# A decoder layer on eight cores: the next magnitudes ahead of the second norm's statistics, and dummy products in two more steps

**Profile.** How to read it: one execution, slowest core, us unless ns; L and a number is a source line. 1 busy time by engine, 2 the same in 40 slices (tenths; PEclk the granted TensorE clock), 3 DMA queues, 4 the chain that set the end, 5 groups by cost and what they waited for, 6 DMA issues and landing times.

```text
span 260.0 us, 4739 instructions; the slowest of 8 cores (256.9 to 260.0 us)
## 1 busy us (share of the span) xinstructions
PE 207.4 (80%) x1592; PEld 116.2 (45%) x1592; DVE 214.6 (83%) x419; ACT 153.6 (59%) x371; POOL 138.2 (53%) x137
## 2 busy tenths in 40 slices
PE   0156685894988889898898898999989889698963
PEld 0034544462455673554554644465434344244431
DVE  3596999999969998598998967768757999999671
ACT  1357269797388563877897886787632234243330
POOL 4633328356355332245556555485652788887740
PEclk9999999998559999999999999999999999999989
DMA  6999966464929522983333232202110000101003
GB/s 135 298 227 338 174 122 128 118 168 81 217 73 225 90 40 43 119 225 83 82 81 82 66 99 64 61 20 24 21 22 20 0 0 4 40 0 40 3 0 81
DMA packets 41239, 24.16 MB, mean 93 GB/s; under 512 B 26624, under 2 KB 34816, under 8 KB 41216
## 3 DMA queue, kind: packets, MB, share of 16 engines
q1 hardware_dynamic: 41136, 23.73, 41.6%
q10 hardware_dynamic: 80, 0.13, 0.1%
HBM read 16.52 MB, written 1.05 MB: 68 GB/s over the span
## 4 chain that ended last, share of the span: by engine, by line
DVE 38%; PE 24%; issue 11%; POOL 9%; ACT 7%; DMA 6%; SPq 3%; POOLq 1%; DVEq 0%; ACTq 0%
DMA w_raw<-in_w_up_dram 6%; DVE nmx L743 4%; PE psum L1243 4%; PE psum L1303 4%; DVE top L792 3%; DVE w_grid L875 3%; PE psum L1261 3%; POOL w_y L557 3%; DVE w_y L866 3%; DVE d_y L726 3%; POOL iq L601 2%; DVE inter L819 2%; DVE w_top L663 2%; PE psum L1231 2%; POOL inter L601 2%
## 5 line engine op out<-in xcount | busy, mean ns | idle before, releaser
L557 POOL TENSOR_TENSOR w_y<-w_raw,w_r 128x1024 f32<-128x1024 f32 x16 | 30.6, 1911 | 26.1 <-DVE w_r L673 26.1
L1028 ACT ACTIVATE p<-psum,nmx 128x512 f32<-128x512 f32 (+3 forms) x64 | 33.4, 534 | 13.1 <-DVE nmx L743 13.1
L743 DVE TENSOR_REDUCE nmx<-psum 128x2 f32<-128x1024 f32 (+3 forms) x32 | 26.1, 817 | 14.3 <-PE psum L1247 14.3
L1325 PE MATMUL psum<-w_gu,xq_t 128*128 128x512 bf16 x128 | 30.1, 379 | 0.8 <-ACT xq_t L1069 0.8
L1224 PE MATMUL psum<-w_abs,ident_b 128*128 128x512 bf16 x32 | 13.4, 511 | 21.7 <-ACT w_abs L963 21.7
L963 ACT ACTIVATE w_abs<-w_y 128x1024 bf16<-128x1024 f32 x16 | 16.8, 1049 | 21.3 <-POOL w_y L557 21.3
L585 POOL TENSOR_SCALAR d_grid<-d_grid 128x512 bf16<-128x512 bf16 x16 | 9.8, 613 | 35.4 <-DVE d_grid L734 35.4
L1243 PE MATMUL psum<-k_sb,q_sb 32*128 32x512 f32 (+3 forms) x128 | 25.9, 480 | 0.3 <-DVE w_grid L875 0.3
L663 DVE TENSOR_REDUCE w_top<-w_raw 128x32 f32<-128x1024 f32 x16 | 19.4, 1214 | 7.6 <-DMA w_raw<-in_w_up_dram 7.5
L1261 PE MATMUL psum<-ident,p 128*128 128x128 f32 x160 | 23.3, 276 | 2.7 <-DVE pt L755 2.4
L1077 ACT ACTIVATE silu<-psum 128x512 f32<-128x512 f32 x16 | 9.6, 597 | 23.0 <-PE psum L1325 23.0
(11 more groups left out here) (108 smaller groups left out, 498.0 us busy)
## 6 DMA issues: line engine op xcount, KB each, us to landing
w_raw<-in_w_gate_dram SPq DMA_DIRECT2D x16, 256.0 KB, 4.3
w_raw<-in_w_up_dram SPq DMA_DIRECT2D x16, 256.0 KB, 4.8
d_raw<-in_w_down_dram SPq DMA_DIRECT2D x16, 256.0 KB, 3.1
x_in<-in_x_dram SPq DMA_DIRECT2D x4, 256.0 KB, 8.9
wq_sb<-in_wq_t_dram SPq DMA_DIRECT2D x1, 1024.0 KB, 14.9
wo_sb<-in_wo_t_dram SPq DMA_DIRECT2D x1, 1024.0 KB, 6.7
out_dram<-x_res SPq DMA_DIRECT2D x7, 128.0 KB, 2.3
wkv_sb<-in_wkv_t_dram SPq DMA_DIRECT2D x1, 512.0 KB, 11.2
```

Of the source, the lines that this page charges most:

```text
L557: pool.tensor_tensor(in_blocks(flat(w_y[:, j % 2])), in_blocks(flat(w_raw[:, j % RAW])), spread(w_r[:, j % SCALES], NB), ALU.mult).then_in ...
L743: dve.tensor_reduce(nmx2[:, u, 2 * pr:2 * pr + 2], where(label)[:, :, 0:(qt + 1) * P], AX_X, ALU.max, negate=True).then_inc(S["nmx_ready"], 1)
L1028: ins = act.activation(p2[:, (4 * u + hh) % P2_RING, 0:m], where(label)[:, hh % 2, 0:m], ACT.Exp, bias=nmx2[:, u, hh:hh + 1], accum_out=su ...
L1325: last = pe.matmul(where(label)[:, j, :], xq_t[:, t % 2, c * P:(c + 1) * P], w_gu[:, j, c, m * CH:(m + 1) * CH], start=(c == 0), stop=(c = ...
```

**Old kernel.**

- three runs: 262.85, 272.38 and 275.73 us, median 272.38
- profiled execution: 262.25 us; span of its slowest core 260.0 us
- busy share of the span: PE 80%, DVE 83%, ACT 59%, POOL 53%
- granted TensorE clock, means of the cores: 0.945 to 0.980
- PEclk by slices of 6.5 us, tenths: nine times 9, then 8, 5, 5 (58.5 to 78 us), then 9
- chain that ended last, by engine: DVE 38%, PE 24%, issue 11%, POOL 9%, ACT 7%, DMA 6%

**Reference program.**

```python
x = x + dilated_attention(layernorm(x))                  # 8 x 512 x 512, 16 heads, segments of 128, every second row
x = x + cross_attention(layernorm(x), ctx, Wq, Wkv_expand, Wout)   # causal softmax, keys and values from ctx
x = x + ffn(layernorm(x), w_gate, w_up, w_down)
# ffn: both operands of each product are rounded in blocks of 32 to a small format
# that shares one power of two per block (_q_act for activations, _q_w for weights)
gate = q_act(x) @ q_w(w_gate).T
up = q_act(x) @ q_w(w_up).T
out = q_act(silu(gate) * up) @ q_w(w_down).T             # I = 2048
```

**Patch.** In ScalarE's program for step j, the magnitudes and the spread powers of step j + 1 now stand ahead of the second norm's statistics, which are taken in steps four, six, eight and ten. In the same steps the normalisation now stands ahead of the copy of the values; both come in one step only in step eight. TensorE's program has `keep_busy` with seven products also in steps seven and eight, in the place of PSUM that the transposed tile 2 takes next.

```diff
-BUSY_AT = (5, 6)
+BUSY_AT = {5: ("xT2", 1), 6: ("xT2", 1), 7: ("xT2", 2), 8: ("xT2", 2)}
...
                     t, part = divmod(j, PARTS)
+                    if j + 1 < STEPS:
+                        magnitudes(j + 1)
+                        spread_powers(j + 1)
                     if part == 0 and 2 <= t < T + 2:
                         act.wait_ge(S["x1_ready"], t - 1)
                         moments_act(act, x_in[:, t - 2, :], 2, t - 2, t - 1)
-                    if j + 1 < STEPS:
-                        magnitudes(j + 1)
-                        spread_powers(j + 1)
                     if j == 0:
                         normalise_act(act, xn1[:, 0, :], 1, 0)
...
+                    if part == 0 and 2 <= t < T + 2:
+                        normalise_act(act, xn[:, t - 2, :], 2, t - 2, with_mean=False)
                     if j in VALUES_AT:
                         take_v(VALUES_AT[j])
-                    if part == 0 and 2 <= t < T + 2:
-                        normalise_act(act, xn[:, t - 2, :], 2, t - 2, with_mean=False)
...
                     if j in BUSY_AT:
                         until_turned(pe, 2)
                         until_turned(pe, 3)
-                        keep_busy(("xT2", 1), 7)
+                        keep_busy(BUSY_AT[j], 7)
```

**Predicted.** The prediction took VectorE to bound the first stage. A 3 us delay on its path, less 1.5 us from the shorter wait of step ten, gave 272.38 + 1.5 = 273.9 us, range 262.5 to 277.5 us.

**Outcome.** The edit cost 2.0% of the run time.

Slower, by some 2%. The changed kernel took 267.81 to 269.15 us in four runs; its ratio to the kernel before is 1.020 (95% interval 1.0154 to 1.0246), some 5.3 us on the 263.8 us that is the mean of 262.85 and 264.74. Four runs of the kernel before stand behind this; two of them (272.38 and 275.73 us) were disturbed and are left out of the ratio, so the two medians, 268.56 before and 268.64 after, are not to be compared.

What follows compares the result with a forecast made beforehand.

Steps and rivals of the forecast that it cites:

- the swap gains nothing for the magnitudes and costs on GpSimd: First stage, four steps: magnitudes at most 0.2 us sooner; GpSimd's next scaled weights slip from 54.20 to 56 or 57.
- The sign: Whole kernel: slower, by 1.5 us on 272.38 us; slower by over 2% had a chance of 0.10.
- the size of the delay: First stage: 3 us of delay left on VectorE's path, with some of it hidden behind VectorE's 5 us a step.
- The gain given back: VectorE's 1.94 us wait before step ten: a held clock and earlier magnitudes shorten it, giving back 1.5 us.
- The path: Delay runs through GpSimd's power before scaled weights, and through TensorE's transposes and keep-busy products before magnitudes; not sized separately.

**Why the prediction came near, and where it fell short.**

**The main cause.** The order of ScalarE makes the loss: where the changed kernel took 1.020 times the kernel before, it was 1.026 with the new order alone and 0.9969 with the added products alone. In the old order the statistics of the second norm lay, in three of their four steps, in a wait for the next scaled weights and cost nothing. In the new one the magnitudes start no sooner in these steps, as their input isn't there (53.05 us against 53.01 in step six), and the statistics come 4 us later (54.94 against 50.97). GpSimd has its power of the variance ahead of the next scaled weights, so it sat idle 16.5 us in four such waits, where it was 3.4. VectorE's stretch from step four to step fifteen grew from 60.2 to 66.2 us.

**That the swap gains nothing for the magnitudes and costs on GpSimd** was forecast, and the trace shows it for the step that the forecast read, step six: at most 0.2 us sooner was said, and the magnitudes began 0.04 us later. It holds in steps four and eight too. In step ten of the slowest core the magnitudes had stood 2.1 us behind their ready weights, and there they did gain; the forecast took all four steps to be alike.

**The sign** was right, slower, and 273.9 us with a range from 262.5 to 277.5 us held the runs (267.81 to 269.15). That the time came as near as it did is luck. It was built on 272.38 us, some 8.6 us above the 263.8 us to which the ratio of 1.020 is taken, while the loss put on it, 1.5 us, was 3.8 us too small; the two errors work against each other, and the range was as wide as the runs before. The loss, not the level, is to be judged.

**The step that failed is the size of the delay.** The forecast left 3 us on VectorE's path, on the ground that "some of it hides behind VectorE's 5 us a step". Measured was 6.8 us, for the new order alone. Two things were wrong. First, the delay was sized too small at its source. The power of the variance was moved by the 1.88 us of the magnitudes and the spread, from 53.18 to "about 55.1 and later, plus what ScalarE waits", and the scaled weights behind it from 54.20 to "56 or 57". But statistics that are taken out of a wait lose the wait too: to the 1.88 us come the 2 us that they had spent in it. The power came at 57.15 and the scaled weights at 57.66; ScalarE itself waited 0.24 us. That some of the delay hides was right: over the four swaps GpSimd's idle time grew by 13.1 us, and VectorE's stretch by 6.0. Second, scaled weights that GpSimd starts late fall on two short VectorE instructions of the same step, the clip of the rounded values and the product that follows it, and these then last until GpSimd is done: a clip of 0.43 us took 2.19 us. Lengthened instructions of VectorE grew from 1.9 to 6.1 us, more than its waits (2.7 to 4.5 us); the forecast counted waits only. On the slowest core the swaps come back as lengthened instructions in steps five, nine and eleven, and as waits before steps seven and twelve.

**The gain given back** was put at 1.5 us. The products alone gave 0.8 us of time, with an interval from 1.7 us to nothing, and 1.1 us of VectorE's stretch; so this term was of the right kind and perhaps somewhat too large: the granted clock from 64 to 78 us rose from 0.53 to 0.88 on the slowest cores, and the 1.94 us wait before step ten shrank to 0.83. 3 - 1.5 gave +1.5 us, where 5.3 us were measured; the chance of 0.84 for a change within 2% stood on that. The interval, 1.0154 to 1.0246, lies on both sides of that bound.

**The path.** The forecast named two: GpSimd's order, and TensorE's queue with the dummy products of steps five and six in it. With the power moved behind the next scaled weights the changed kernel kept 1.011 of the kernel before and a stretch of 63.9 us against 66.2, so the first path carries roughly half. The second is there as well: the products of step five started 2.5 to 3.1 us after VectorE's step six in the changed kernel, at most 1.2 us after it before, and magnitudes seven stand behind them. At that place the trace of the changed kernel parts lateness from clock. On five cores the seven products ran at a granted clock of 1.00, took 1.67 us, and VectorE waited 0.78 to 1.44 us before step seven; on three they ran at 0.50, took 3.15 us, and it waited 3.36 to 3.61. Late products thus cost some 1.2 us there and the half clock some 2 us more. Over the whole stretch the five cores lost as much as the three (65.8 to 67.0 against 65.9 to 66.3 us), so in the changed kernel the clock at that place does not decide the loss. With the products of step five taken out, the changed kernel took 1.0286 times the kernel before, no gain: the wait before step seven went, and on five cores 2.9 to 4.1 us came before step nine. How the half that is left after the power is moved divides between late copies of ScalarE and the half rate was not separated by a run.

**What to carry to other kernels.**

Before swapping two pieces of an engine's queue, look at when the input of the one that is to come first is ready: work that lies in a wait is free, and moving it behind the wait delays it by more than the length of what passes it: here by 4 us, 1.9 of the magnitudes and spread that went ahead and 2 of its own that no longer hid. Look at each place of the swap: in one of the four steps there was no such wait. Then look at who waits for the piece that was moved back, and what stands behind that waiter in its own queue. Count lengthened instructions of the busy engine as well as its waits. Test the parts of a mixed change apart: here one part gave 0.3%, which is not clear of the noise, and the other cost 2.6%.

**What the hardware showed that was not expected.**

A small VectorE instruction can stand still for nearly the whole length of a GpSimd instruction. VectorE's clip on SBUF takes 0.43 us; in the changed kernel the one that began at 84.70 us, in the same moment as GpSimd's scaled weights (84.70 + 1.91 = 86.61), ended at 86.89, 0.28 us after them. On another core of the changed kernel a masking of 128 by 32 powers stood still in the same way; GpSimd's scaled weights are the first row:

```profile
55.93 1.91 POOL L557 TENSOR_TENSOR w_y<-w_raw,w_r 128x1024 f32<-128x1024 f32 x1
56.09 1.79 DVE L668 TENSOR_SCALAR w_pow<-w_top 128x32 int32<-128x32 int32 x1
```

It takes 0.17 us elsewhere; here it ended at 57.88, 0.04 us after the scaled weights (55.93 + 1.91 = 57.84). The Trainium skill, "SBUF — State Buffer", section "Who interferes with whom", says that VectorE in a two-port mode and GpSimd take a shared pair of ports in turn, and that the one which comes second stands still for the whole instruction of the first. The trace agrees, with the 0.28 and 0.04 us above; which mode the two instructions ran in no row says. When the power was moved so that GpSimd's scaled weights started earlier, VectorE's lengthenings fell from 6.1 to 2.7 us, yet the time fell by only about half of the loss, since waits partly took their place (4.5 to 5.4 us).

The same seven products, in the same place and after the same 0.77 to 0.79 us without work, took 1.67 us at a granted clock of 1.00 on five cores of the changed kernel and 3.15 us at 0.50 on the other three, in one execution. With the added products alone it was six cores and two. So the clock at a given place is not a property of the program alone, and a gain that hangs on it differs by core. The granted clock of so short a stretch does not always show it: with the power moved behind the next scaled weights the products took 3.15 us on six cores, and the clock read 1.00 on four of them.
